# A feature-crossing tower in float32: more chunks in three f32r passes, a first tile in blocks, one shared copy of the field scales

### What does this kernel compute?

```python
e = stack([tbl_f[ids[:, f]] for f in range(39)], axis=1)          # (2048, 39, 16)
x1 = relu(einsum('bhd,bmd,shm->bsd', e, e, W1) + b1[None, :, None])
x2 = relu(einsum('bhd,bmd,shm->bsd', e, x1, W2) + b2[None, :, None])   # x1 over h of W2, e over m
z = concatenate([x1.sum(-1), x2.sum(-1)], axis=-1)
h = concatenate([z, dense_ctx], axis=1)
h = maximum(h @ W_top1 + b_top1, 0)
h = maximum(h @ W_top2 + b_top2, 0)
y = h @ W_top3                                                     # (2048, 1)
```

### What does the change do?

Two more of the six chunks (2 and 3, beside 4 and 5) go as three f32r passes in all quarters. The order in which x1's bank takes the chunks becomes 0, 1, 2, 3, rest, 4, 5, and for the first two quarters 2, 3, 4, 5, 0, 1, rest, and there the rest is one plain float32 matmul that needs no stacked copies. All places are set anew. In place of one copy of the fields for ScalarE and one for VectorE there is one for both, made by ScalarE in two halves of the dimensions; the copy out of the gathered rows moves from VectorE to ScalarE too, except for the first tile. The sums over the dimensions of p1 and p2 are two adds each, not a reduce. The first tile's fields are gathered, copied, transposed, kept and written in five blocks with a semaphore for each step. In the tail, the first matmuls of the tower wait for the bank that each writes, not for all of layer 2, and the product with the dense features comes after those with p1 for all four banks; its operand lies where the high parts of the pairs were.

```diff
--- before.py
+++ after.py
@@ -29,7 +29,7 @@
 ONES, OTHERS = 2, 3
 CHUNKS = ONES * OTHERS
 CHUNK_SHIFTS = 3
-SPLIT = (4, 5)
+SPLIT = (2, 3, 4, 5)
 NS = len(SPLIT)
 SHIFTED = CHUNK_SHIFTS * FIELDS
 EXTRA = P - SHIFTED
@@ -73,53 +73,55 @@
...
-FIELDS_AT = (2, 3)
-TURN_AT = (2, 9)
-KEEP_AT = (3, 0)
-PAIRS_AT = {(1, 9): (2, 0), (3, 1): (2, 1), (3, 3): (2, 2), (3, 9): (2, 3),
-            (0, 1): (1, 4), (0, 3): (1, 5)}
-USE_AT = {(3, 0): (2, 0), (3, 5): (2, 1), (3, 8): (2, 2), (0, 2): (1, 3),
-          (1, 0): (1, 4), (1, 2): (1, 5), (1, 4): (1, CHUNKS)}
-HIGH_AT = {(0, 2): (1, 4), (0, 5): (1, 5)}
-LOW_AT = {(0, 6): (1, 4), (0, 9): (1, 5)}
-REST_AT = {(1, 1): (2, 0)}
-REST_HIGH_AT = {(2, 2): (2, 0)}
-REST_LOW_AT = {(2, 6): (2, 0)}
-
-FIRST_PAIRS_AT = {(0, 1): (1, 0), (0, 3): (1, 1), (0, 6): (1, 2), (0, 9): (1, 3),
-                  (1, 1): (1, 4), (1, 3): (1, 5)}
-FIRST_USE_AT = {(0, 5): (1, 0), (0, 7): (1, 1), (0, 9): (1, 2), (1, 2): (1, 3),
-                (1, 9): (1, 4), (2, 0): (1, 5), (2, 1): (1, CHUNKS)}
-FIRST_HIGH_AT = {(1, 4): (1, 4), (1, 5): (1, 5)}
-FIRST_LOW_AT = {(1, 6): (1, 4), (1, 9): (1, 5)}
-FIRST_REST_AT = {(0, 6): (1, 0), (2, 6): (2, 0)}
-FIRST_REST_HIGH_AT = {(0, 8): (1, 0), (3, 0): (2, 0)}
-FIRST_REST_LOW_AT = {(1, 1): (1, 0), (3, 6): (2, 0)}
-FIRST_X1_AT = (2, 2)
-X1_AT = (1, 5)
-SPLIT_AT = (2, 1)
+FIELDS_AT = (2, 4)
+TURN_AT = (3, 2)
+KEEP_AT = (3, 4)
+LATER_AT = (1, 4)
+SOONER_AT = (1, 4)
+USE_ORDER = [0, 1, 2, 3, CHUNKS, 4, 5]
+PAIRS_AT = {(3, 6): (2, 0), (3, 9): (2, 1), (0, 1): (1, 2), (0, 3): (1, 3), (1, 1): (1, 4), (1, 3): (1, 5)}
+USE_AT = {(0, 0): (1, 0), (0, 4): (1, 1), (1, 4): (1, 2), (1, 6): (1, 3), (1, 8): (1, CHUNKS),
+          (2, 4): (1, 4), (2, 6): (1, 5)}
+HIGH_AT = {(0, 4): (1, 2), (0, 7): (1, 3), (1, 5): (1, 4), (1, 7): (1, 5)}
+LOW_AT = {(0, 6): (1, 2), (0, 9): (1, 3), (1, 6): (1, 4), (1, 9): (1, 5)}
+REST_AT = {(2, 1): (2, 0)}
+REST_HIGH_AT = {(2, 5): (2, 0)}
+REST_LOW_AT = {(2, 9): (2, 0)}
+
+HEAD_ORDER = [2, 3, 4, 5, 0, 1]
+FIRST_PAIRS_AT = {(0, 3): (1, 2), (0, 6): (1, 3), (0, 9): (1, 4), (1, 1): (1, 5), (1, 3): (1, 0), (1, 6): (1, 1)}
+FIRST_USE_AT = {(1, 2): (1, 2), (1, 4): (1, 3), (1, 6): (1, 4), (1, 8): (1, 5), (2, 0): (1, 0), (2, 2): (1, 1),
+                (2, 4): (1, CHUNKS)}
+FIRST_HIGH_AT = {(0, 5): (1, 2), (0, 8): (1, 3), (1, 2): (1, 4), (1, 5): (1, 5)}
+FIRST_LOW_AT = {(0, 9): (1, 2), (1, 1): (1, 3), (1, 3): (1, 4), (1, 6): (1, 5)}
+FIRST_REST_AT = {(1, 9): (1, 0), (2, 6): (2, 0)}
+FIRST_REST_HIGH_AT = {(3, 0): (2, 0)}
+FIRST_REST_LOW_AT = {(3, 6): (2, 0)}
+X1_AT = (2, 8)
+SPLIT_AT = (3, 1)
...
-P1_AT = (1, 9)
+P1_AT = (0, 9)
...
-FIRST_TABLES = 26
-LAST_SLAB = 2
+FIRST_TABLES = 19
+LAST_SLAB = 5
+FIRST_GATHER_SLAB = 7
+BLOCK_FIELDS = P // DIM
 LAST_TABLES = FIELDS - FIRST_TABLES
...
-        dve_fields = sb("dve_fields", [P, FIELDS, DIM])
...
-        dense3 = sb("dense3", [3 * DENSE, BATCH], f32r)
...
+        w1_rest_whole = sb("w1_rest_whole", [REST, S1])
...
-        dense_parts = dense3[:]
+        dense_parts = pairs_high[:].rearrange("p c n -> p (c n)")[0:3 * DENSE, :]
...
+            def write_first_fields():
+
+                for b in range(BLOCKS_T):
+                    n = min(P, FLAT - P * b)
+                    if b < BLOCKS_T - 1:
+                        sp.wait_ge(first_kept, b + 1)
+                    else:
+                        sp.wait_ge(fields_t_kept, 1)
+                    sp.dma_start(rows_out[P * b:P * b + n, :],
+                                 fields_t[0:n, b, :]).then_inc(first_out if b < BLOCKS_T - 2 else fields_out, 16)
+                    if b == again - 1:
+                        write_wrapped_blocks(sp)
+                    if b == again:
+                        write_wrapped_rows(sp)
+
...
+                if nth in (0, 1):
+                    spread_one(0)
+                    sp.dma_start(other[SHIFTED:P, p, 0:EXTRA_OTHERS, :],
+                                 from_dram(q, other_first(0, CHUNK_SHIFTS), [row, EXTRA], [ONES * row, EXTRA_OTHERS])
+                                 ).then_inc(extra_spread[p], 16)
+                    spread_other(1)
+                    spread_one(1)
+                    spread_other(2)
+                    spread_other(0)
+                    return
...
-                sp.wait_ge(rest_low_made, quarter + 1)
+                sp.wait_ge(rest_low_made, quarter - 1)
...
+            write_first_fields()
+            sp.wait_ge(first_out, 16 * (BLOCKS_T - 2))
             sp.wait_ge(ones_made, 2)
-            write_fields(0, first=True)
             for quarter in range(AHEAD):
-                if quarter == 1:
-                    sp.wait_ge(rest_copied, 32)
                 spread_fields(0, quarter, nth=quarter)
-            copy_rest(1)
...
+                gather(f, idx, into=first_gathered[f // BLOCK_FIELDS])
...
+            def keep_first_fields_t():
+
+                for b in range(BLOCKS_T):
+                    n = min(P, FLAT - P * b)
+                    if b < BLOCKS_T - 1:
+                        act.wait_ge(first_turned, b + 1)
+                    else:
+                        act.wait_ge(fields_turned, 1)
+                    nc.scalar.activation(fields_t[0:n, b, :], turned[0:n, b % 2, 0:P],
+                                         ACT.Copy).then_inc(first_kept if b < BLOCKS_T - 1 else fields_t_kept, 1)
+
...
-            keep_fields_t(0, first=True)
-            act.wait_ge(fields_t_kept, 1)
-            write_wrapped(act)
+            keep_first_fields_t()
             act.wait_ge(ones_made, 2)
+            act.wait_ge(first_out, 16 * (BLOCKS_T - 2))
             act.wait_ge(fields_out, 16 * OUT_DMAS)
             spread_rest(act, 0)
-            make_rest_high(0, nth=0)
-            act.wait_ge(rest_low_made, 1)
-            act.dma_start(rest_bits[REST:2 * REST, :], rest_bits[0:REST, :]).then_inc(rest_copied, 16)
-            act.dma_start(rest_bits[2 * REST:REST_ROWS, :], rest_low_bits).then_inc(rest_copied, 16)
             for c in SPLIT:
-                make_pairs_high(c, 0)
+                make_pairs_high(c, 0, nth=0)
             keep_x1(0, 0, nth=0)
...
+            def copy_fields(t):
+                act.wait_ge(gathered, t * (16 * FIELDS))
+                act.wait_ge(fields_turned, t)
+                act.wait_ge(act_fields_copied, t * 2)
+                nc.scalar.activation(fields[:], rows[:], ACT.Copy).then_inc(fields_copied, 1)
+
+            def copy_act_fields(half):
+
+                dims = slice(DIM // 2 * half, DIM // 2 * (half + 1))
+                nc.scalar.activation(act_fields[:, :, dims], fields[:, :, dims],
+                                     ACT.Copy).then_inc(act_fields_copied, 1)
...
-                act.wait_ge(fields_copied, t + 1)
-                if not first:
-                    act.wait_ge(parts_scaled, t * (NA * SLABS))
-                nc.scalar.activation(act_fields[:], fields[:, 0:FIELDS, :], ACT.Copy).then_inc(act_fields_copied, 1)
-                act.wait_ge(act_fields_copied, t + 1)
+                if first:
+                    act.wait_ge(fields_copied, 1)
+                    copy_act_fields(0)
+                    copy_act_fields(1)
+                act.wait_ge(act_fields_copied, t * 2 + 1)
...
+                            if (d, g) == SOONER_AT and q == 0 and not first:
+
+                                act.wait_ge(terms_added, t * (SLABS * D_TERMS))
+                                act.wait_ge(parts_scaled, t * (SLABS * NA))
+                                copy_act_fields(1)
+                            if (d, g) == FIELDS_AT and q == (1 if first else 0) and not last:
+                                copy_fields(t + 1)
+                            if (d, g) == LATER_AT and q == 2 and not last:
+
+                                act.wait_ge(fields_copied, t + 2)
+                                act.wait_ge(terms_added, t * (SLABS * D_TERMS) + SLABS // 2 * D_TERMS)
+                                act.wait_ge(parts_scaled, t * (SLABS * NA) + SLABS // 2 * NA)
+                                copy_act_fields(0)
+                            if (d, g) == KEEP_AT and q == (1 if first else 0) and not last:
+                                keep_fields_t(t + 1, second=first)
...
-            def copy_fields(t, first=False):
-                dve.wait_ge(gathered, t * (16 * FIELDS) + 16 * FIELDS)
-                if not first:
-
-                    dve.wait_ge(fields_turned, t)
-                    dve.wait_ge(act_fields_copied, t)
-                    dve.wait_ge(dve_fields_copied, t)
-                nc.vector.tensor_copy(fields[:], rows[:]).then_inc(fields_copied, 1)
+            def copy_first_fields():
+
+                for b in range(BLOCKS_T):
+                    f = slice(BLOCK_FIELDS * b, min(BLOCK_FIELDS * (b + 1), FIELDS))
+                    dve.wait_ge(first_gathered[b], 16 * (f.stop - f.start))
+                    nc.vector.tensor_copy(fields[:, f, :], rows[:, f, :]).then_inc(
```

(153 more changed lines are left out.)

99 lines of the change are left out of this document (52 added, 47 removed).

### What did one profiled run look like?

One profiled execution on the slowest core, in us unless ns is written; L12 is line 12 of the kernel. 1 busy time (PEld: TensorE's weight loads), 2 busy tenths in 40 slices (PEclk: granted clock), 3 DMA queues, 4 the chain that ended last, 5 costly groups with the idle time before them and its releaser, 6 DMA issues.

```text
span 2265.5 us, 44635 instructions
## 1 busy us (share of the span) xinstructions
PE 2154.2 (95%) x8960; PEld 1659.8 (73%) x8960; DVE 1991.5 (88%) x5416; ACT 1841.1 (81%) x6513; POOL 1275.5 (56%) x1198
## 2 busy tenths in 40 slices
PE   0599999999999999999999999999999999999999
PEld 0377777777777777777777777777777777777766
DVE  1479999999999999999999999999999999998982
ACT  1378888888888888888888888888888888888874
POOL 7756465665647465565647556474656647474220
PEclk9999999999999999999999999999999999999989
DMA  3678888888878888888888888888888888888670
GB/s 92 132 148 178 169 174 181 180 167 183 178 163 175 180 181 164 180 179 168 178 183 179 169 172 179 181 172 172 183 178 175 167 184 180 167 179 177 117 127 1
DMA packets 173187, 373.27 MB, mean 165 GB/s; under 512 B 31381, under 2 KB 89881, under 8 KB 172809
## 3 DMA queue, kind: packets, MB, share of 16 engines
q0 software_dynamic: 94944, 257.16, 63.1%
q1 hardware_dynamic: 77554, 113.90, 16.4%
q10 hardware_dynamic: 488, 0.44, 0.1%
HBM read 102.31 MB, written 7.35 MB: 48 GB/s over the span
## 4 chain that ended last, share of the span: by engine, by line
PE 69%; DMA 12%; DVE 8%; SPq 5%; issue 4%; POOL 2%; ACT 1%; DVEq 1%; ACTq 0%; POOLq 0%
PE parts L1073 18%; PE parts L1075 18%; PE parts L1074 18%; DMA rest<-rest_low 7%; PE x_sum L1038 7%; DMA spread_from<-fields_t 3%; DVE lanes L946 3%; POOL rows L497 2%; PE x_sum L1030 1%; SPq L431 1%; PE x_sum L1031 1%; PE x_sum L1032 1%; DVE pairs L773 1%; PE parts L1104 1%; PE x_sum L1022 1%
## 5 line engine op out<-in xcount | busy, mean ns | idle before, releaser
L1073 PE MATMUL parts<-w_high,x_high 128*128 128x512 f32 (+1 forms) x2560 | 1095.8, 428 | 10.8 <-DVE lanes L946 7.4
L946 DVE SCALAR_TENSOR_TENSOR lanes<-parts,dve_fields,lanes 128x128 f32<-128x128 f32 x3328 | 953.0, 344 | 118.5 <-PE parts L1075 118.3
L674 ACT ACTIVATE lanes<-parts,act_fields 128x128 f32<-128x128 f32 x3072 | 882.9, 396 | 210.3 <-PE parts L1075 180.7
L1075 PE MATMUL parts<-w_high,x_low 128*128 128x512 f32 (+1 forms) x2560 | 990.2, 387 | 0.0
L1074 PE MATMUL parts<-w_low,x_high 128*128 128x512 f32 (+1 forms) x2560 | 987.9, 386 | 0.0
L674 ACT ACTIVATE scaled<-parts,act_fields 128x128 f32<-128x128 f32 x3072 | 851.2, 409 | 69.5 <-PE parts L1075 65.5
L497 POOL DMA_INDIRECT rows<-tbl,idx x663 | 787.9, 1188 | 203.1 <-issue 201.8
L1073 PEld LDWEIGHTS parts<-w_high,x_high 128*128 128x128 f32 x2560 | 481.9, 188 | 166.7 <-issue 53.8
L1074 PEld LDWEIGHTS parts<-w_low,x_high 128*128 128x128 f32 x2560 | 482.3, 188 | 145.1 <-issue 60.4
L525 POOL DMA_DIRECT2D lanes<-scaled x256 | 246.7, 964 | 553.2 <-ACT scaled L674 493.4
L1075 PEld LDWEIGHTS parts<-w_high,x_low 128*128 128x128 f32 x2560 | 480.9, 188 | 97.5
(11 more groups left out here) (111 smaller groups left out, 897.1 us busy)
## 6 DMA issues: line engine op xcount, KB each, us to landing
lanes<-scaled POOLq DMA_DIRECT2D x256, 768.0 KB, 9.4
lanes<-lanes POOLq DMA_DIRECT2D x256, 192.0 KB, 8.7
other<-spread_from SPq DMA_DIRECT2D x192, 234.0 KB
one<-spread_from SPq DMA_DIRECT2D x128, 234.0 KB
rows<-tbl,idx POOLq DMA_INDIRECT x663
rest<-rest SPq DMA_DIRECT2D x63, 74.0 KB
rest<-rest_low SPq DMA_DIRECT2D x63, 74.0 KB
spread_from<-fields_t SPq DMA_DIRECT2D x16, 256.0 KB, 6.3
```

What stands on the lines that cost most here:

```text
L674: last_one = nc.scalar.activation(into, parts[:, g % BANKS, S2 * j:S2 * (j + 1)], ACT.Copy, scale=act_fields[:, m, i:i + 1])
L946: nc.vector.scalar_tensor_tensor(out=into, in0=part, scalar=scale, in1=into if made else b2_rows[:], op0=ALU.mult, op1=ALU.add).then_inc(t ...
L1073: nc.tensor.matmul(into, high, w2_high[:, w], start=True, stop=False)
L1075: nc.tensor.matmul(into, low, w2_high[:, w], start=False, stop=True).then_inc(parts_made, 1)
```

### How fast was the old version?

| | before |
|---|---|
| median of 3 runs | 2271.73 us |
| profiled execution, its own time | 2267.31 us |
| span of the profile | 2265.5 us |
| TensorE matmul (PE) busy | 2154.2 us (95%), 8960 instructions |
| VectorE (DVE) busy | 1991.5 us (88%) |
| ScalarE (ACT) busy | 1841.1 us (81%) |
| GpSimd (POOL) busy | 1275.5 us (56%) |
| DVE x_sum to x_low, one of 64 (128x512) | 681 ns |
| ACT copy to pairs_high, one of 128 (117x512) | 656 ns |
| DVE copies of the fields, 128x624, 16 of each of two | 477 and 493 ns |
| DVE reduces of p1 and p2, 16 of each | about 1060 ns |
| first x_sum matmul of the head, first layer-2 matmul | at 70.11 us, at 81.81 us |
| first and last start of the p1 reduce, once a tile | 217.6 us, 2177.8 us |

### Faster or slower?

The kernel now needs 1.3% more time.

The changed kernel takes 2297.1 us (median of 6 runs, 2290.54 to 2308.28) against 2272.09 us for the kernel before (6 runs): 1.0126 times as long, interval 1.0099 to 1.0153. It is slower by 25 us. Its profiled execution took 2302.83 us, with a span of 2300.9 us.

The account below looks back on a forecast made before the run. The prediction took TensorE to set the loop's pace, with VectorE following closely. Loop 8, head 15 and tail 4 us sum to 27 us off 2271.7, so 2245 us, 8 times in 10 within 2222 to 2268 us.

Parts of the forecast that it names:

- Two more chunks in f32r passes take 22 us off TensorE: Loop: three f32r passes cost 0.69 us against 0.86 us plain; two chunks in 64 quarters take off about 22 us.
- VectorE, with 31.7 us of work a quarter, eats two thirds of the gain: Loop: VectorE's work becomes 31.7 us against TensorE's 32.3 us a quarter; banks freed later eat two thirds of the gain.
- The prediction's rival, VectorE as pacemaker with 2279 us: Loop: VectorE sets pace, quarter 33.1 us; loop loses 26 against 19 us won outside; 2279 us; slower given 0.12.
- The loop gives 8 us: Loop: 8 us gained, after VectorE's later freeing of banks eats two thirds of TensorE's about 22 us.
- The head gives 15 us, since the rest needs no copies in the first two quarters: Head: rest without DMA copies about 9 us net, fields in blocks some 2, kept clock some 4; 15 us.
- The fields in blocks save 2 us: Head: the fields in blocks save some 2 us behind the last gather.
- The tail gives 4 us: Tail: the 4.5 us wait for the dense operand falls behind twelve passes, giving 4 us.

### Why was the prediction wrong: it summed the work of VectorE and did not look at order?

**The main cause.** The change is slower because its new places put small jobs that TensorE waits for right behind large or many ones on two in-order queues. On SyncE's queue the DMA copies of the rest always followed a spread (12 us of issue), but the spread now comes later: the second copy is issued 1.6 us behind the start of the spread's last issue, against 7.5 us before (medians). In the first tile they also stand behind a late write of the fields. On VectorE's queue three jobs stand ahead of the scaling that frees a bank, and one chunk's pairs are begun only 0.7 us before TensorE takes them. With the copies put ahead of the spreads and two of VectorE's jobs moved, and nothing else changed, the same kernel took 2234.35 us: 0.9848 of the kernel before, where the changed kernel took 1.0126. That is 63 us apart in 2297. The copies ahead alone gave 1.0061 (2282.59 us), the two jobs moved alone 1.0198 (2304.69 us). So with the copies ahead, moving the two jobs is worth 48 us, and with the jobs moved, putting the copies ahead is worth 70 us.

**"Two more chunks in f32r passes take 22 us off TensorE": right.** A chunk went from 0.86 to 0.68 us. With them put back to plain float32 in the mended kernel, the time rose from 2234.35 to 2260.31 us, 26 us. In the kernel with only the first tile's late copy mended it rose by 14 us. The Trainium skill, FP8 and Floating Point Precision, section TensorE Precision Notes, says that true float32 takes four passes through the array. At 0.23 us a pass, four against three would be 0.92 against 0.69 us (an estimate by that page); the trace shows 0.86 against 0.68.

**"VectorE, with 31.7 us of work a quarter, eats two thirds of the gain": this step failed.** The two added low parts cost 0.68 us each, as forecast; in all, VectorE's busy time in tiles 1 to 15 rose from 30.5 to 31.3 us a quarter. But its busy time was taken as if it were a limit. In the undisturbed tiles of the changed kernel TensorE waited 3.7 us a tile for VectorE, at two fixed places. With the two added low parts taken away the waits stayed at 3.7 us. With two jobs moved and all the work kept, they fell to 0.7 us, and an undisturbed tile went from 131.2 to about 128 us. In the fastest kernel VectorE is busy for 96.3%, and taking the two low parts out of it (chunks 2 and 3 plain again) made it slower by 26 us. What counted in the loop was what stood ahead of the jobs that TensorE waits for. The prediction's rival, VectorE as pacemaker with 2279 us, got the direction and part of the size, by the wrong mechanism. Only in the last tile does the added work look like a cost, as told below.

**"The loop gives 8 us": wrong in sign.** Tiles 1 to 15 took 45 us more. The undisturbed tile is 1.1 us longer, some 16 us over fifteen. The waits for the rest grew by 11 us in these tiles (3.6 to 14.8 us). And TensorE ran at 1.2 GHz for 30.7 us of them, where the kernel before never did; that is up to 15 us lost (an estimate: half of the stretch). The remainder was not taken apart. The last tile alone took 138.2 us against 128.2. With chunks 2 and 3 plain again it took 130.9 instead of 137.6 us (first tile's late copy mended) and 131.7 instead of 135.5 us (both orders mended). So in this tile, which also holds work of the tower, the two converted chunks cost more than they gave; of what they add, the runs do not tell which part does it.

**"The head gives 15 us, since the rest needs no copies in the first two quarters": right where it looked, and given back two quarters later.** The first quarter of tile 0 fell from 51.8 to 33.8 us, 18 us, more than forecast. The third rose from 33.8 to 51.7 us. TensorE waited 17.1 us for the copies of the rest for quarter 3, which the queue issued at 166 us, 2 us after they were wanted. The prediction counted the waits for the rest in the first two quarters, and put at nothing what the new place of the write (quarter 1 instead of 0) does to the later copies behind it. With that one copy put ahead of the write, the wait came back in the next quarter with 12.7 us. With all copies ahead of the spreads, tile 0 took 136.7 us instead of 151.5.

**"The fields in blocks save 2 us": not seen.** Layer 2 began 1 us earlier only, at 80.8 us. The last gather began at 55.5 instead of 50.9 us: one gather took 5.56 us instead of 0.95, while VectorE ran its subtraction of 5.35 us over 128x4992 elements, which the change had moved ahead of the field copies, in among the gathers. So the way from the last gather to layer 2 is shorter by 5.6 us, and the late gather took 4.6 us of that back.

**"The tail gives 4 us": the sign right, the size twice that.** It fell from 75.1 to 66.7 us. The granted clock in the last 84 us was 0.98, against 0.92 in the last 85 us before. That is some 5 us (an estimate: 0.08 x 85 less 0.02 x 84) beside the removed wait for the dense operand, and the prediction did not count it.

**What is shown and what is not.** That order on the two queues makes the changed kernel slow is shown by the two edits together. The same edits were not tried in the kernel before; its own waits for the rest were 11.3 us up to 135 us and 6.1 us in the loop. That the later place of the last pairs is what brought the spread up to the copies is read from the traces and was not tried by itself, nor was the shared copy of the fields, made by ScalarE; after both edits no wait for it stands among the larger ones.

### What carries over to other kernels?

Before a busy share is read as a limit, look for the few places where the pacing engine waits in every period, and for what stands ahead of the releasing job on its queue: moving a job can be worth more than removing one. When a place in a schedule is moved, follow everything behind it on the same in-order queue, DMA issue included, to the next deadline. Mend both queues before judging: here either edit alone gave +0.6% or +2.0%, and both gave -1.5%.

### What did the runs show of the hardware?

A large VectorE subtraction with two SBUF inputs held up a gather issued by GpSimd until it ended. Timeline of the kernel after:

```profile
20.23 5.35 DVE L1000 TENSOR_TENSOR w_low<-lanes,w_high 128x4992 fp32r<-128x4992 f32 x1
20.84 5.56 POOL L539 DMA_INDIRECT rows<-tbl,idx  x1 [0.30 <-issue]
```

And of the kernel before, where the same pair meets behind the head's last gather and costs the head nothing:

```profile
53.61 5.37 DVE L909 TENSOR_TENSOR w_low<-lanes,w_high 128x4992 fp32r<-128x4992 f32 x1
...
54.48 5.36 POOL L497 DMA_INDIRECT rows<-tbl,idx  x1 [0.71 <-POOL idx L515]
```

The other gathers of the head take 0.94 to 1.2 us. The Trainium skill, SBUF — State Buffer, section Who interferes with whom, says that a VectorE instruction with two SBUF inputs contends with a GpSimd instruction that reads SBUF, and that the ports they share are an exclusive lock. Both traces agree: the gather ends 0.8 and 0.9 us behind the subtraction, after 5.56 and 5.36 us.

The time from a copy's issue to its landing was long and varied. A copy of 74 KB behind a spread landed after 15.0 us in tile 0 and after 25.0 us in another tile, where TensorE waited for it at 1116.9 us (the chain of waits of the kernel after):

```profile
1091.86 24.97 DMA rest<-rest_low
1116.87 0.73 PE x_sum L1135
1117.60 0.32 PE parts L1186
1117.92 0.32 PE parts L1187
1118.24 0.32 PE parts L1188
1118.56 0.43 PE parts L1186
```

Behind the wait the passes over 512 columns take 0.43 us instead of 0.23, and the granted clock from 1117 to 1122 us is 0.66, a mix of the levels of 1.2 and 2.4 GHz. So this wait cost more than its own 4.3 us.

What stood just ahead of such a copy mattered. In tiles 1 to 15 of the kernel before, TensorE waited for the five copies issued 1.6 to 3.2 us behind the start of a spread's last issue (0.1 to 1.2 us each) and for none of the others, at 4.5 us or more. With the copies issued ahead of the spreads (15 us or more behind the last one in all but a few quarters), there was no such wait in the loop at all. In the changed kernel 55 of 62 copies were issued within 3 us of it, and TensorE waited for 8 of them: being so near is not enough by itself.
